# Place of the third shared unit in each expert pass, 13 or 2, with 14 or 3 filler products ahead of the first combine product

## The diff under test

The third shared unit moves from place 13 to place 2, so that the routed units stand at places 3 to 24 without a break. The first half begins at place 3 in place of 2, and with it the first combine product of pass 0 is issued at unit 5 in place of 4. The combine product of the second half still stands at place 14 and waits for one more `hid`. In pass 0 the steps of the first routing are spread over four units in place of three, three attention steps stand one unit later, and 3 filler products replace 14. The host lays the weight rows out in the new order.

```diff
--- before.py
+++ after.py
@@ -21,8 +21,8 @@
 SHARED = I * NS
 UNITS = EU + -(-SHARED // P)
 HID = UNITS * P
-SHARED_AT = (0, 1, HU + 2)
-HALF_AT = (2, HU + 3)
+SHARED_AT = (0, 1, 2)
+HALF_AT = (3, HU + 3)
 SD = 8
 GATE_AT = 32
 SMALL = GATE_AT + SD
@@ -44,7 +44,7 @@
 R_STATS, R_MV, R_POW, R_Z, R_TURN, R_OUT, R_LO, R_COPY, R_LOGIT, R_GUARD, R_SCORE = 0, 1, 1, 3, 7, 8, 8, 9, 10, 10, 10
 R_RANK, R_TURN_CW, R_CW_OUT = (11, 12, 13, 14, 15, 16, 17, 18, 19, 20), 22, 23
 B_EARLY, B_LATE = (8, 9, 10, 12, 13, 14, 15), (18, 19, 20, 21, 22, 23, 24)
-A_QKV, A_KV, A_TURN = {2: (3, 5, 6, 7), 3: (11, 12, 13, 14)}, {2: 9, 3: 16}, {2: 10, 3: 17}
+A_QKV, A_KV, A_TURN = {2: (3, 6, 7, 8), 3: (11, 12, 13, 14)}, {2: 9, 3: 16}, {2: 10, 3: 17}
 PIECE_AT = (0, 1, 2, 3, 3, 8, 9, 15, 16)
 FIRST_C = HALF_AT[0] + 2
 M_TURN, M_SUM, M_STATS, M_MV, M_POW, M_Z, M_TURN_Z, M_OUT = 1, 2, 4, 5, 6, 8, 11, 12
@@ -909,7 +909,7 @@
                     if u == UNITS - 1:
                         hid(p, u, first)
                     if first and u <= HALF_AT[0]:
-                        beside([first], (R_RANK[3], R_RANK[6], UNITS)[u])
+                        beside([first], (R_RANK[3], R_RANK[5], R_RANK[7], UNITS)[u])
                     beside(sides, u)
 
             nc.vector.memset(filler[:, :], 1.0).then_inc(filler_ready, 1)
@@ -1143,7 +1143,7 @@
 
                         half = HALF_AT.index(u)
                         if half or not first:
-                            pe.wait_ge(hid_ready, p * UNITS + u - 1 if half else p * UNITS)
+                            pe.wait_ge(hid_ready, p * UNITS + u if half else p * UNITS)
                             combine(p, half, blk)
 
                     if not first or u >= 2:
@@ -1155,7 +1155,7 @@
                         down((u - LAG) % UNITS, p * UNITS + u - LAG + 1)
                     beside(sides, u)
                     if first and u == FIRST_C:
-                        fill(PS_C, 14)
+                        fill(PS_C, 3)
                         beside([first], UNITS)
                         combine(p, 0, blk)
```

## The program it belongs to

```python
def _L0_ffn_ref(...):                     # E = 16 experts, K = 4, I = 176, NS = 2
    topk_idx, topk_w = _gate(x, gate_w, gate_bias)
    combine_w = (one_hot(topk_idx, E) * topk_w[..., None]).sum(1)
    g = einsum('th,eih->tei', x, gate_proj)
    u = einsum('th,eih->tei', x, up_proj)
    act = silu(g) * u
    y = einsum('tei,ehi,te->th', act, down_proj, combine_w)
    sg = x @ shared_gate_w.T
    su = x @ shared_up_w.T
    y = y + silu(sg) * su @ shared_down_w.T
...
x = x + attn_a(layernorm(x)); x = x + ffn(layernorm(x))
x = x + attn_b(layernorm(x)); x = x + ffn(layernorm(x))
```

## Baseline

| what | value |
|---|---|
| time, median of 3 (lowest to highest) | 518.89 us (514.3 to 520.05) |
| time of the profiled execution | 514.69 us |
| its span | 512.9 us |
| granted TensorE clock, mean | 0.994 |
| busy TensorE / its weight loads | 492.9 us (96%) / 393.7 us (77%) |
| busy VectorE | 392.1 us (76%) |
| busy ScalarE | 291.3 us (57%) |
| busy GpSimd | 317.5 us (62%) |

### Profiler output for the unedited kernel

How to read it: one execution, slowest core, us unless ns; L and a number is a source line. 1 busy time by engine, 2 the same in 40 slices (tenths; PEclk the granted TensorE clock), 3 DMA queues, 4 the chain that set the end, 5 groups by cost and what they waited for, 6 DMA issues and landing times.

```text
span 512.9 us, 8327 instructions
## 1 busy us (share of the span) xinstructions
PE 492.9 (96%) x2319; PEld 393.7 (77%) x2319; DVE 392.1 (76%) x1000; ACT 291.3 (57%) x534; POOL 317.5 (62%) x308
## 2 busy tenths in 40 slices
PE   7888799999999999999999999999999999999995
PEld 3655587888888877887878877887878888888883
DVE  5667878868778788969788778969788779856563
ACT  3645476465445566555765566555765555555552
POOL 5755986666456575566656675566656665656663
PEclk9989999999999999999999999999999999999998
DMA  8431000000000000000000000000000000000000
GB/s 289 110 104 51 27 1 1 0 2 1 1 0 2 0 1 1 3 0 0 0 0 0 0 0 0 0 0 0 0 0 0 22 1 2 0 22 20 1 1 20
DMA packets 9135, 8.77 MB, mean 17 GB/s; under 512 B 1795, under 2 KB 6932, under 8 KB 9108
## 3 DMA queue, kind: packets, MB, share of 16 engines
q1 hardware_dynamic: 8436, 7.99, 5.3%
q10 hardware_dynamic: 672, 0.46, 0.3%
HBM read 7.40 MB, written 1.05 MB: 16 GB/s over the span
## 4 chain that ended last, share of the span: by engine, by line
PE 54%; POOL 22%; issue 17%; DVE 4%; ACT 2%; POOLq 1%; DVEq 0%; ACTq 0%
POOL hid_lo L408 19%; PE ps L1115 15%; PE ps L1118 15%; PE ps L1119 15%; PE ps L955 1%; PE ps L960 1%; PE ps L984 1%; PE ps L1034 1%; POOL route_rstd L366 1%; PE ps L1018 1%; PE ps L1024 1%; DVE rot_b L655 1%; PE ps L992 1%; PE ps L1063 1%; POOL rec_rstd L366 1%
## 5 line engine op out<-in xcount | busy, mean ns | idle before, releaser
L408 POOL TENSOR_TENSOR hid_lo<-hid_sb,hid_hi 128x512 fp32r<-128x512 f32 x200 | 258.2, 1291 | 174.2 <-ACT hid_hi L550 174.0
L558 ACT ACTIVATE silu_sb<-ps 128x512 f32<-128x512 f32 x200 | 118.7, 594 | 93.2 <-PE ps L1119 92.1
L908 DVE TENSOR_TENSOR act_sb<-ps,silu_sb 128x512 f32<-128x512 f32 x176 | 120.8, 686 | 64.7 <-ACT silu_sb L558 32.7
L550 ACT ACTIVATE hid_hi<-hid_sb 128x512 fp32r<-128x512 f32 x200 | 125.7, 628 | 73.7 <-DVE hid_sb L891 70.0
L891 DVE TENSOR_TENSOR hid_sb<-ps,act_sb 128x512 f32<-128x512 f32 x176 | 120.2, 683 | 7.6 <-PE ps L1128 2.3
L1115 PE MATMUL ps<-xh,gate_proj_hi 128*128 128x512 f32 (+1 forms) x200 | 86.6, 433 | 0.0
L1115 PE MATMUL ps<-hid_hi,down_proj_hi 128*128 128x512 f32 x200 | 78.8, 394 | 3.6 <-POOL hid_lo L408 3.6
L1115 PE MATMUL ps<-xh,up_proj_hi 128*128 128x512 f32 (+1 forms) x200 | 81.3, 407 | 0.7 <-DVE act_sb L908 0.7
L1118 PE MATMUL ps<-xl,gate_proj_hi 128*128 128x512 f32 (+1 forms) x200 | 78.3, 392 | 0.6 <-DVE xl L719 0.6
L1119 PE MATMUL ps<-xh,up_proj_lo 128*128 128x512 f32 (+1 forms) x200 | 78.5, 393 | 0.0
L1119 PE MATMUL ps<-xh,gate_proj_lo 128*128 128x512 f32 (+1 forms) x200 | 78.4, 392 | 0.0
(11 more groups left out here) (194 smaller groups left out, 521.5 us busy)
## 6 DMA issues: line engine op xcount, KB each, us to landing
stage<-gate_proj_dram SPq DMA_DIRECT2D x5, 320.0 KB, 2.8
stage<-up_proj_dram SPq DMA_DIRECT2D x5, 320.0 KB, 3.8
stage<-down_proj_dram SPq DMA_DIRECT2D x5, 320.0 KB, 3.5
out_dram<-xcur SPq DMA_DIRECT2D x4, 256.0 KB, 2.3
x_tok<-x_dram SPq DMA_DIRECT2D x3, 256.0 KB, 6.2
sin_t<-sin_dram SPq DMA_DIRECT2D x2, 256.0 KB, 4.9
x_tok<-x_dram ACTq DMA_DIRECT2D x1, 256.0 KB, 4.7
cos_t<-cos_dram SPq DMA_DIRECT2D x2, 128.0 KB, 4.3
```

The source lines that it names most:

```text
L408: nc.gpsimd.tensor_tensor(hid_lo[:, u % HBUF, :], hid_sb[:, u % 2, :], hid_hi[:, u % HBUF, :].bitcast(f32), ALU.subtract).then_inc(lo_read ...
L550: nc.scalar.activation(hid_hi[:, u % HBUF, :], hid_sb[:, u % 2, :], ACT.Copy).then_inc(hi_ready, 1)
L558: nc.scalar.activation(silu_sb[:, u % 2, :], bank(PS_G[u % 2]), ACT.Silu).then_inc(silu_ready, 1)
L908: nc.vector.tensor_tensor(dst[:, u % 2, :], bank(PS_U[u % 2]), silu_sb[:, u % 2, :], ALU.mult).then_inc(told, 1)
```

## A guess before measuring

The prediction took TensorE to bound the kernel where the change acts, with VectorE about a unit behind. Its sum was 518.9 + 6.6 (switches of halves) - 2.0 (pass 0) = 523.5 us, 0.9% slower, range 515.5 to 528.

## Timing with the edit

The edit cost 2.4% of the run time.

| | before | after |
|---|---|---|
| time, median of 6 (lowest to highest) | 514.34 us (513.47 to 520.05) | 527.71 us (526.88 to 533.26) |
| span of the profiled execution | 512.9 us | 526.4 us |
| busy TensorE | 492.9 us | 496.1 us |

The ratio is 1.0245 (95% interval 1.0196 to 1.0294): about 13 us slower. Single executions of one kernel differ by about a per cent; the medians take in all of them, the ratios leave out those more than 1.5% above the fastest of their kernel.

The account below looks back on a forecast made before the run.

Parts of the forecast that it names:

- The outcome held likeliest: Whole kernel: time within 1% of the kernel before, chance 0.5; slower by over 1% had 0.4, faster by over 1% 0.1.
- the loss at the switches: Place 14, all passes: the second half's combine product waits for `hid` of unit 13 behind side work; 6.6 us in all.
- The part of the loop passes: Four loop passes: the recurrence's gate product, 0.86 us, shortens the 1.4 us standstill to 0.55 each, 2.2 together.
- the gain of 2 us in pass 0: Pass 0, first routing: one more unit, 2.0 us, runs on TensorE where fourteen fillers ran; three fillers take the rest.
- that slack: Pass 0: fillers hold TensorE to 48.6, weights split by 46.3; VectorE's extra `act`, 0.68 us, was to fit between.
- The rival named in the prediction: Place 13: VectorE has less backlog, `hid` of 13 arrives in time, only pass 0's 2 us count: 517 us; no own chance.

## Looking back

### Why the prediction had the right sign and a third of the size

The change was forecast to cost 4.6 us: 6.6 us at the switches of halves, where the combine weights of the second half of the routed units overwrite those of the first, less 2.0 us in pass 0. It cost 13.4 us by the medians (514.34 to 527.71). The forecast time, 523.5 us, lies nearer to the measured one than its sum deserves, because it was reckoned from a median before of 518.89 us, which further runs brought down to 514.34. That is luck, and so is that 527.71 us still lies in the range up to 528. The outcome held likeliest, within 1% (0.5), did not come; slower by over 1% had been given 0.4.

What held: the loss at the switches. The combine product of the second half now waits for the multiplication (`hid`) of unit 13, which VectorE issued behind a step of side work, the third ranking step of the next block's routing, 1.0 us. Forecast were 1.3 us in pass 0, 1.4 in passes 1 and 6, 0.55 in each loop pass, 0.3 in pass 7, 6.6 together; measured by the starts of the units 1.4, 1.2 and 1.5, about 0.5, and 0.4, 6.4 together. The part of the loop passes rested on the recurrence's gate product of 0.86 us lying ahead of the wait on TensorE, and it does. With `hid` of unit 13 alone moved ahead of the ranking step, the switches cost 2.2 us and the kernel took 523.04 us. What makes up these 2.2 us, in passes 0, 1, 6 and 7, was not followed.

What failed: the gain of 2 us in pass 0, "One unit more, 2.0 us, now runs there", with VectorE's extra `act` said to fit "into that slack". The step that failed is the overlap: the extra unit brings with it the down products of unit 2, and only VectorE was looked at as their supplier. They need GpSimd's low part of unit 2 (`hid_lo`), and GpSimd had the reciprocal deviation of the next routing ahead of it, which waits for VectorE's statistics at the end of the first routing. In the kernel before, these down products came after the combine product, and TensorE's longest wait for a low part was 0.7 us. Now TensorE stood 3.9 us ahead of the combine product, which came at 55.1 in place of 49.6 us, and ran at half clock until 60 us; at unit 9 the kernel was 2.2 us late in place of 2.0 early. With only that order on GpSimd turned, the combine product was back at 49.6 us with one unit more done ahead of it, which is the forecast gain, and the time was 524.06 us. That unit 9 was 2.0 us early there too is in part luck, as two waits changed that the sum did not have: TensorE waited 1.9 us in place of 0.7 for the first `act` behind the combine product, and no longer the 2.1 us that its q-k-v products had waited for ScalarE in the kernel before.

What was left out: the diff also moves three of the four q-k-v products of block 2 one unit later, while the k-v product that needs their keys stays at unit 9. The prediction gave this no price, for good or ill. The waits of 2.1 us just named are gone, but ScalarE keeps the last keys one unit later, TensorE waits 2.9 us for them, and with a slower clock behind it (0.72 of full speed from 72 to 78 us) units 9 to 11 lose 4.8 us.

The main cause of the outcome is thus that TensorE waits for work that stands behind something else in the queues of VectorE, GpSimd and ScalarE: 6.44 us at the switches, 2.24 us lost ahead of unit 9 where a gain was forecast, and 4.84 us at the k-v product, which is 13.5 us, the difference of the spans. With the orders on VectorE and GpSimd turned, the k-v product moved one unit later, and the shared units still at 0, 1 and 2, the kernel took 513.77 us beside 512.85 us of the kernel before, ratio 0.9984 (0.9946 to 1.0023). So the loss came with side work that had been placed for the old order. That the place of the shared units by itself costs nothing is not shown, as the last time is a balance: by the starts of the units that kernel is 2.3 us early at unit 9 of pass 0, loses 1.8 us up to unit 13 and 1.8 us at the switches, and wins 2.3 us at unit 8 of three loop passes, for a reason that was not followed.

The rival named in the prediction, that VectorE, relieved at place 2, would reach place 13 with less backlog, did not come about: in a loop pass of the changed kernel `act` of unit 13 starts at 266.81, 0.43 us after TensorE's down products of that unit's place have begun, the same lag that unit 17 had before.

The fillers do not explain the loss. TensorE's wait of 3.9 us lies ahead of them, and in the kernel before, 3 in place of 14 let the clock fall to 0.84 and 0.79 of full speed for nine microseconds behind the combine product, and yet each unit from unit 9 of pass 0 on began 1.5 to 1.6 us earlier (512.58 us, ratio 0.9964, interval 0.9918 to 1.0010, which by itself does not tell it from no difference). The changed kernel with 14 fillers was not run.

The Trainium skill, "Perfetto Trace Analysis", section Identifying Performance Opportunities, says that the same gap repeating on the engine that should be full can mean too little SBUF or PSUM. The gap at the switch repeats in every pass and hangs on a single bank of combine weights, so the trace agrees thus far; but here one instruction moved in VectorE's program took away two thirds of it with the bank as it was. A second bank was not tried.

### What to carry to other kernels

When a change lets one engine run a piece of work earlier, follow each operand of that piece back through every engine that makes it, and read what stands ahead of it in that engine's program: an order that cost nothing may become the longest wait. Side work that is tied to unit numbers is part of the schedule of those units; if a unit's kind or place changes, the side work, and the consumers of steps that move, must be placed again. Subtracting the start of each unit in two traces shows in one table where the time went, and tells a loss paid once from one paid in each pass.

### What the runs showed of the hardware

The same wait of TensorE does not always cost the same clock. The wait of 2.9 us for the rotated keys at unit 9 stands alike in the profiles of the changed kernel, of the one with GpSimd's order turned and of the one with `hid` of unit 13 moved ahead. From unit 9 to unit 11 the first lost 4.8 us against the kernel before (granted clock 0.72 from 72 to 78 us), the second 4.6 (0.72 from 66 to 72 us), and the third 3.3 (1.00 from 66 to 84 us). So a single profile does not fix the price of such a wait.

In the kernel with GpSimd's order turned, `hid` of unit 13 moved ahead and the k-v product one unit later, TensorE's waits of up to 0.7 us for `hid_lo` number four in place of seven before; in three of the loop passes 0.7 to 0.8 us is won at unit 8. What ended those waits was not followed.
